# Down product and expert bias as three f16 products of halves, with the up product three experts ahead

**Trace summary.** One profiled execution on the slowest core, in us unless ns is written; L12 is line 12 of the kernel. 1 busy time (PEld: TensorE's weight loads), 2 busy tenths in 40 slices (PEclk: granted clock), 3 DMA queues, 4 the chain that ended last, 5 costly groups with the idle time before them and its releaser, 6 DMA issues.

```text
span 718.3 us, 17139 instructions
## 1 busy us (share of the span) xinstructions
PE 615.7 (86%) x5484; PEld 506.7 (71%) x5484; DVE 538.0 (75%) x1789; ACT 326.5 (45%) x821; POOL 441.9 (62%) x465
## 2 busy tenths in 40 slices
PE   2669558755067999999999999999999999999996
PEld 1321436644035888888898888888888888888873
DVE  8999987873645778877777777887777777788563
ACT  1582234433002444555555554455455555444563
POOL 6450088787577777776767666666666766676000
PEclk9765688997566999999999999999999999999999
DMA  9800011110133333333333333333333333333000
GB/s 259 268 1 0 3 45 42 51 42 29 28 103 104 105 113 113 112 111 96 111 103 103 88 103 96 103 96 103 103 96 103 103 99 92 92 108 104 9 9 12
DMA packets 45981, 62.15 MB, mean 87 GB/s; under 512 B 19939, under 2 KB 34872, under 8 KB 45944
## 3 DMA queue, kind: packets, MB, share of 16 engines
q0 software_dynamic: 18352, 46.26, 21.9%
q1 hardware_dynamic: 25778, 15.22, 7.5%
q10 hardware_dynamic: 1814, 0.20, 0.2%
HBM read 53.77 MB, written 7.89 MB: 86 GB/s over the span
## 4 chain that ended last, share of the span: by engine, by line
PE 69%; POOL 14%; DVE 8%; issue 5%; DMA 2%; ACT 1%; POOLq 0%; SPq 0%
PE py L1287 25%; PE ph L1278 18%; PE pagg L1213 15%; POOL rec_scratch L557 11%; DVE posf L749 3%; PE pagg L1225 3%; PE pmisc L1267 2%; POOL stage L582 2%; PE pmisc L1125 1%; PE pmisc L1258 1%; PE pagg L1233 1%; DMA stage<-h_scratch,gidx 1%; PE ptr L1251 1%; ACT wide L1096 1%; DVE w1p L722 1%
## 5 line engine op out<-in xcount | busy, mean ns | idle before, releaser
L582 POOL DMA_INDIRECT stage<-h_scratch,gidx x342 | 333.4, 975 | 142.4 <-issue 96.9
L1096 ACT ACTIVATE wide<-ph,b1T,fac 128x128 f32<-128x128 f32 (+1 forms) x400 | 157.9, 452 | 225.7 <-PE ph L1278 216.5
L1287 PE MATMUL py<-w2s,wide 128*128 128x256 f32 (+1 forms) x800 | 211.2, 387 | 3.5 <-ACT wide L1096 3.5
L1278 PEld LDWEIGHTS ph<-wide,w1p 128*128 128x128 f16 x2400 | 148.5, 98 | 30.2 <-ACT wide L1096 1.6
L1278 PE MATMUL ph<-wide,w1p 128*128 128x128 f16 (+1 forms) x2400 | 164.4, 218 | 0.0
L1213 PE MATMUL pagg<-stage 128*128 128x256 f16 x1026 | 152.4, 281 | 10.5 <-DMA stage<-h_scratch,gidx 9.7
L950 DVE SCALAR_TENSOR_TENSOR wide<-py,sm,wide 128x256 f32<-128x256 f32 (+1 forms) x200 | 96.0, 480 | 76.6 <-PE py L1287 75.1
L1287 PEld LDWEIGHTS py<-w2s,wide 128*128 128x128 f32 (+1 forms) x800 | 134.2, 188 | 20.2 <-ACT wide L1096 4.2
L1213 PEld LDWEIGHTS pagg<-stage 128*128 128x128 f16 x1026 | 106.8, 115 | 20.4 <-issue 11.7
L557 POOL DMA_INDIRECT rec_scratch<-cellrow,placeof x56 | 79.3, 1416 | 61.5 <-ACT cellrow L1027 44.8
L864 DVE TENSOR_TENSOR stage<-stage,recd 128x512 f16<-128x512 f16 x250 | 98.6, 420 | 2.4
(11 more groups left out here) (233 smaller groups left out, 709.9 us busy)
## 6 DMA issues: line engine op xcount, KB each, us to landing
stage<-h_scratch,gidx POOLq DMA_INDIRECT x342
xt<-in_x SPq DMA_DIRECT2D x1, 3072.0 KB
h_scratch<-hs SPq DMA_DIRECT2D x24, 128.0 KB, 1.7
out<-wide SPq DMA_DIRECT2D x24, 128.0 KB
w1s<-in_L_ffn_w SPq DMA_DIRECT2D x1, 2048.0 KB, 12.1
w2s<-in_L_ffn_w SPq DMA_DIRECT2D x1, 2048.0 KB, 11.5
rec_scratch<-w1p POOLq DMA_DIRECT2D x1, 929.0 KB, 9.1
rec_scratch<-cellrow,placeof POOLq DMA_INDIRECT x56
```

Source lines behind the costliest of these rows:

```text
L582: pool.indirect_dma_start(G[:, c, :, :].rearrange("p s d -> p (s d)"), None, h_dram[:, :], bass.IndirectOffsetOnAxis(ap=gidx[:, q, c:c + 1 ...
L1096: ins = a.activation(hT[:, e % 2, m, 0:tokens(b)], ph[e % 2][:, m * P:m * P + tokens(b)], ACT.Gelu, bias=b1T[:, e * KC + m:e * KC + m + 1] ...
L1278: ins = t.matmul(ph[e % 2][:, m * P:m * P + tokens(b)], lhsT=w1p[:, w, e, c, m * P:(m + 1) * P], rhs=x2p[:, q, r, c, 0:tokens(b)], start=( ...
L1287: ins = t.matmul(py[e % 2][0:tokens(b), 0:D], lhsT=hT[:, e % 2, m, 0:tokens(b)], rhs=w2s[:, e * KC + m, :], start=(m == 0), stop=(m == KC ...
```

**Starting point.**

| what | value |
|---|---|
| time, median of 3 runs (lowest to highest) | 723.91 us (722.63 to 725.91) |
| the profiled execution: its time / its span | 720.11 us / 718.3 us |
| granted TensorE clock over the span, share of full speed | 0.917 |
| PE busy | 615.7 us (86%) |
| DVE busy | 538.0 us (75%) |
| POOL busy | 441.9 us (62%) |
| ACT busy | 326.5 us (45%) |
| chain that ended last, by engine | PE 69%, POOL 14%, DVE 8%, issue 5% |
| chain that ended last, costliest lines | down product 25%, up product 18%, edge sums 15%, indirect stores 11% |

**Task.**

```python
# x: (3125, 256) f32; src, dst: 50000 edges, dst sorted; 8 experts of 256x256, two per token
h = layernorm(x) @ weight
x = x + segment_sum(edge_weight[:, None] * h[dst], src, 3125) + b
t = layernorm(x)
probs = softmax(t @ router_w.T); rw, re = top_k(probs, 2); rw = rw / rw.sum(-1)
combine = zeros((3125, 8)).at[rows, re].set(rw)
out = t
for e in range(8):
    hid = gelu(t @ w1[e] + b1[e])
    out = out + combine[:, e:e + 1] * (hid @ w2[e] + b2[e])
return x + out
```

**Change tried.** The hidden activations and `w2` are each scaled by a power of two and split into a high and a low f16 half. The down product is then the sum of three f16 products (high by high, low by high, high by low) instead of one f32 product. The scale of the activations comes from a bound made on the chip out of the sum of squares of `w1` and the sum of `b1`; ScalarE sums them, TensorE spreads them, and 13 small VectorE operations make the factors. For each expert of each block ScalarE writes the high half after the GELU and VectorE the low half; the down product waits for the low half. The experts' bias becomes two f16 products over a padded operand that holds both halves of the weights and of `b2`. The up product and the GELU run three experts ahead instead of two (`LA = 3`), the high half of `w1` is made four spans before the end of the sort, and the transposition of tokens stands ahead of the edge sum in its step. The semaphores, small tiles and setup loads are left out here.

```diff
+    E0, E1 = 64, 96
+    LA = 3
+    HB = 4
...
+        w2p = w1s[:, :, :].rearrange("p a n -> p (a n)").bitcast(f16).rearrange("p (s e c n) -> p s e c n", s=2, e=NE, c=KC)
...
+        b2p = sb("b2p", [P, 2, D], f16)
...
+        hp = xt[:, 0:HB, :].rearrange("p a d -> p (a d)").bitcast(f16).rearrange("p (a s c n) -> p a s c n", a=HB, s=2, c=KC)
+        sm = sb("sm", [P, 2, 128])
...
-        combT = slots_k[0:NE, 0:2 * P].rearrange("e (a n) -> e a n", a=2)
+        combT = sb("combT", [P, 2, P], f16)
...
+            def bounds():
+                dve.wait_ge(s_amaxT2, 1)
+                chain(v.reduce_max(amaxT2[:, :], pmisc[0:4, 0:P], AX.X))
+                v.tensor_scalar(amaxd2[:, :], ident[0:4, 0:4], amaxT2[:, :], None, ALU.mult).then_inc(s_amaxd2, 1)
+            def scales():
+                dve.wait_ge(s_amaxb2, 1)
+                chain(v.tensor_scalar(pw2[:, :], pmisc[:, P:P + 4], 1e-12, None, ALU.max))
+                chain(v.tensor_single_scalar(pw2[:, :].bitcast(i32), pw2[:, :].bitcast(i32), 0x7F800000, ALU.bitwise_and))
+                chain(v.tensor_single_scalar(root[:, :].bitcast(i32), pw2[:, 0:1].bitcast(i32), 1, ALU.arith_shift_right))
+                chain(v.tensor_scalar(root[:, :].bitcast(i32), root[:, :].bitcast(i32), 1.0, float(0x1FC00000), ALU.mult, ALU.add))
+                chain(v.tensor_scalar(root[:, :], root[:, :], 256.0, None, ALU.mult))
+                chain(v.scalar_tensor_tensor(root[:, :], pw2[:, 2:3], 2.0, root[:, :], ALU.mult, ALU.add))
+                chain(v.tensor_single_scalar(pw3[:, 0:1].bitcast(i32), root[:, :].bitcast(i32), 0x7F800000, ALU.bitwise_and))
+                chain(v.tensor_copy(pw3[:, 1:3], pw2[:, 1:4:2]))
+                chain(v.tensor_scalar(ipw3[:, :].bitcast(i32), pw3[:, :].bitcast(i32), -1.0, float(0x7F000000), ALU.mult, ALU.add))
+                chain(v.tensor_scalar(fac[:, 5:8], ipw3[:, :], 2.0 ** 14, None, ALU.mult))
+                chain(v.tensor_scalar(fac[:, 8:9], pw3[:, 0:1], pw3[:, 1:2], 2.0 ** -28, ALU.mult, ALU.mult))
+                chain(v.tensor_scalar(fac[:, 9:10], fac[:, 5:6], fac[:, 6:7], 2.0 ** 10, ALU.mult, ALU.mult))
+                v.tensor_scalar(fac[:, 10:11], pw3[:, 2:3], 2.0 ** -24, None, ALU.mult).then_inc(s_fac2, 1)
             lows = 0
             dve.wait_ge(s_const, 12)
             for n in range(NS):
                 batch(n)
+                if n == NS - 6:
+                    bounds()
+                elif n == NS - 2:
+                    scales()
                 for h in range(lows, min(LB, max(lows, 2 * n - 1))):
                     low_rows(h)
                     lows = h + 1
             dve.wait_ge(s_hi, 1)
             for e in range(NE):
                 v.tensor_tensor(w1p[:, 1, e, :, :], w1s[:, e * KC:(e + 1) * KC, :], w1p[:, 0, e, :, :], ALU.subtract).then_inc(s_split, 1)
+            dve.wait_ge(s_b2hi, 1)
+            v.scalar_tensor_tensor(b2p[E0:E0 + NE, 1, :], b2s[E0:E0 + NE, :], fac[E0:E0 + NE, 7:8], b2p[E0:E0 + NE, 0, :], ALU.mult, ALU.subtract).then_inc(s_b2lo, 1)
+            dve.wait_ge(s_hi2, 1)
+            for e in range(NE):
+                v.tensor_tensor(w2p[:, 1, e, :, :], w2s[:, e * KC:(e + 1) * KC, :], w2p[:, 0, e, :, :], ALU.subtract).then_inc(s_split2, 1)
...
-                rout(v.tensor_scalar(t[:, 32:34], t[:, 24:26], t[:, 6:7], None, ALU.mult))
+                rout(v.tensor_scalar(t[:, 32:34], t[:, 24:26], t[:, 6:7], fac[:, 8:9], ALU.mult, ALU.mult))
                 v.tensor_scalar(t[:, 40:48], iota_row[:, 0:NE], t[:, 4:5], t[:, 32:33], ALU.is_equal, ALU.mult)
                 rout(v.tensor_scalar(t[:, 48:56], iota_row[:, 0:NE], t[:, 5:6], t[:, 33:34], ALU.is_equal, ALU.mult))
-                v.tensor_tensor(t[:, 56:64], t[:, 40:48], t[:, 48:56], ALU.add).then_inc(s_comb, 1)
+                v.tensor_tensor(t[:, 64:128].rearrange("p (a n) -> p a n", a=2)[:, :, 0:NE], t[:, None, 40:48].to_broadcast([P, 2, NE]),
+                                t[:, None, 48:56].to_broadcast([P, 2, NE]), ALU.add).then_inc(s_comb, 1)
...
-                v.tensor_tensor(acc[:, q, :], acc[:, q, :], pmisc[:, 256:512], ALU.add).then_inc(s_yacc, 1)
+                v.scalar_tensor_tensor(acc[:, q, :], pmisc[:, 256:512], fac[:, 10:11], acc[:, q, :], ALU.mult, ALU.add).then_inc(s_yacc, 1)
+            def low_weights(b, q):
+                dve.wait_ge(s_cTc, b + 1)
+                v.scalar_tensor_tensor(combT[E1:E1 + NE, q, :], ptr[E1:E1 + NE, 256:256 + P], fac[E1:E1 + NE, 9:10], combT[E1:E1 + NE, q, :], ALU.mult, ALU.subtract)\
+                 .then_inc(s_cTlo, 1)
+            def low_hidden(b, e):
+                n = tokens(b)
+                dve.wait_ge(s_hhi, NE * b + e + 1)
+                v.scalar_tensor_tensor(hp[:, e % HB, 1, :, 0:n], hT[:, e % 2, :, 0:n], fac[:, 5:6], hp[:, e % HB, 0, :, 0:n],
+                                       ALU.mult, ALU.subtract).then_inc(s_hl, 1)
             def add_expert(b, q, e):
                 dve.wait_ge(s_y, NE * b + e + 1)
                 wait(dve, s_yacc, (NE + 1) * b + added(e))
                 n = tokens(b)
-                v.scalar_tensor_tensor(acc[0:n, q, :], py[e % 2][0:n, 0:D], sm[0:n, q, 56 + e:57 + e], acc[0:n, q, :],
+                v.scalar_tensor_tensor(acc[0:n, q, :], py[e % 2][0:n, 0:D], sm[0:n, q, 64 + e:65 + e], acc[0:n, q, :],
                                        ALU.mult, ALU.add).then_inc(s_yacc, 1)
...
+                    if exp and e + 2 < NE:
+                        low_hidden(b - 2, e + 2)
+                    if mid and e + 2 >= NE:
+                        low_hidden(b - 1, e + 2 - NE)
                     if exp:
                         add_expert(b - 2, q, e)
+                    if exp and e == 1:
+                        low_weights(b - 2, q)
                     if exp and e == 2:
                         add_bias(b - 2, q)
...
+            scrap = wide[:, 0:4, :, :].rearrange("p t a d -> p (t a d)").bitcast(f16)
+            act.wait_ge(s_w1sum, 1)
+            act.wait_ge(s_pads, 4)
+            a.activation(scrap, w1s[:, :, :].rearrange("p a n -> p (a n)"), ACT.Square, accum_out=amax2[:, 0:1]).then_inc(s_sums2, 1)
+            act.wait_ge(s_w2, 16)
+            act.wait_ge(s_sums2, 1)
+            a.activation(scrap, w2s[:, :, :].rearrange("p a n -> p (a n)"), ACT.Abs, accum_out=amax2[:, 1:2]).then_inc(s_sums2, 1)
+            act.wait_ge(s_w, 64)
+            act.wait_ge(s_sums2, 2)
+            a.activation(scrap[0:NE * KC, 0:P], b1n[:, :], ACT.Abs, accum_out=amax2[0:NE * KC, 2:3]).then_inc(s_sums2, 1)
+            act.wait_ge(s_sums2, 3)
+            a.activation(scrap[:, 0:D], b2s[:, :], ACT.Abs, accum_out=amax2[:, 3:4]).then_inc(s_sums2, 1)
...
+                if n == NS - 4:
+                    act.wait_ge(s_scaled, 1)
+                    act.wait_ge(s_where, 1)
+                    a.copy(w1p[:, 0, :, :, :].rearrange("p e c n -> p (e c) n"), w1s[:, :, :]).then_inc(s_hi, 1)
             cells_out(NS - 1, (NS - 1) % 2)
-            act.wait_ge(s_scaled, 1)
-            act.wait_ge(s_where, 1)
-            a.copy(w1p[:, 0, :, :, :].rearrange("p e c n -> p (e c) n"), w1s[:, :, :]).then_inc(s_hi, 1)
+            act.wait_ge(s_fac2, 1)
+            act.wait_ge(s_sums2, 4)
+            a.mul(w2s[:, :, :], w2s[:, :, :], fac[:, 6:7]).then_inc(s_scaled2, 1)
+            a.mul(b2p[:, 0, :], b2s[:, :], fac[:, 7:8]).then_inc(s_b2hi, 1)
+            act.wait_ge(s_split, NE)
+            act.wait_ge(s_scaled2, 1)
+            a.copy(w2p[:, 0, :, :, :].rearrange("p e c n -> p (e c) n"), w2s[:, :, :]).then_inc(s_hi2, 1)
...
-                a.copy(combT[:, q, :], ptr[0:NE, 256:256 + P]).then_inc(s_cTc, 1)
+                wait(act, s_yb, b - 1)
+                a.mul(combT[E0:P, q, :], ptr[E0:P, 256:256 + P], fac[E0:P, 9:10]).then_inc(s_cTc, 1)
             def hidden(b, e):
+                n = tokens(b)
                 act.wait_ge(s_h1, NE * b + e + 1)
-                wait(act, s_y, NE * b + e - 1)
+                wait(act, s_hl, NE * b + e - 1)
                 for m in range(KC):
-                    ins = a.activation(hT[:, e % 2, m, 0:tokens(b)], ph[e % 2][:, m * P:m * P + tokens(b)], ACT.Gelu,
+                    ins = a.activation(hT[:, e % 2, m, 0:n], ph[e % 2][:, m * P:m * P + n], ACT.Gelu,
                                        bias=b1T[:, e * KC + m:e * KC + m + 1], scale=fac[:, 3:4])
                 ins.then_inc(s_gelu, 1)
+                act.wait_ge(s_gelu, NE * b + e + 1)
+                wait(act, s_y, NE * b + e - HB + 1)
+                a.mul(hp[:, e % HB, 0, :, 0:n], hT[:, e % 2, :, 0:n], fac[:, 5:6]).then_inc(s_hhi, 1)
             def turn(b, q, agg, mid, exp):
                 for e in range(NE):
                         copy_tokens(b - 1, 1 - q)
                     if mid and e == 5:
                         copy_logits(b - 1, 1 - q)
-                    if exp and e + 2 < NE:
-                        hidden(b - 2, e + 2)
+                    if exp and e + LA < NE:
```

(89 more changed lines are left out.)

**Outcome.** Slower: a run takes 9.1% more time than it did.

The kernel with the change takes 789.01 us (median of 4 runs, 786.01 to 791.86), the kernel before 723.27 us beside it: ratio 1.0906, 95% interval 1.0851 to 1.0962. It is slower by 66 us. The forecast had the direction right and 735 us, far too little.

The account below looks back on a forecast made before the run. The prediction took VectorE to bound the kernel at 20.5 us a turn, 0.6 us more over 22 full turns: 724 + 13 - 5 (last two turns) + 3 (preparation) = 735 us, 80% range 715 to 750 us.

Parts of the forecast that it names:

- TensorE saves 1.8 us a turn and then needs 18.0 us: Down product: six f16 records instead of four f32 save about 0.2 us a step; TensorE alone then needs 18.0 us a turn.
- VectorE gets 2.9 to 3.6 us of work: VectorE's queue: eight low halves a turn, 2.7 to 3.4 us, plus 0.2 us for the weights' low half.
- VectorE then needs 20.0 to 20.7 us a turn: VectorE's turn: 15.4 us busy, 1.7 us latency that stays, 2.9 to 3.6 us new work; the bottleneck moves to VectorE.
- The exponentials come 0.3 us later: ScalarE's exponentials stand behind one more operation; the wait of 0.45 us for them probably grows by some 0.3 us.
- The end gives 5 us back: Last two turns, with little other VectorE work: TensorE's saving and the longer lead give back about 5 us.
- The preparation costs 3 us: Preparation of w2 and of the scales, mostly beside the indirect stores: +3 us.
- The rival, that the new operations fill VectorE's latencies (19.1 us a turn, 705 us): VectorE's 1.7 us of latency is filled by new operations: 19.1 us a turn, about 705 us; chance of over 0.5% faster 0.20.

**Why the prediction was wrong in size.**

**The main cause.** The change made TensorE's share of a turn cheaper and lengthened a loop that goes through VectorE, ScalarE and TensorE once a turn, until this loop and no longer TensorE set the pace. The loop holds one block's norm, its low half of the tokens (or its transposition and logits), the first up product and its GELU, the exponentials with a loading of ScalarE's function table before and behind them (1.28 us each), and the GELUs queued behind those; beside these, and a little shorter, run the probabilities and combine weights. VectorE's queue then leads to the next block's statistics and norm. A turn takes 22.74 us instead of 19.86 us, and 20 turns make 57.5 of the 66 us. With the low halves of the activations left out, everything else of the change in place, a turn took 20.49 us and the kernel 736.5 us (one run); so 2.25 of the 2.88 us a turn come from VectorE's low halves, by their work and by the waits on them. This agrees with their places: each low half starts the next operation 0.40 us later in VectorE's queue (one starts at 521.98 us, the operation behind it at 522.38 us), and six of the eight a turn stand inside the loop, 6 x 0.40 = 2.4 us. The weights' low half (0.36 us) stands in it too; with the bias product put back to f32 and this operation gone, the stretch from the combine weights to the next norm was 0.52 us shorter. That the order in the loop counts was shown by moving alone: with ScalarE's exponentials put ahead of the GELU of expert 0, and the low half of that expert behind the combine weights, the same work took 769.0 us instead of 789.0 us.

**TensorE saves 1.8 us a turn and then needs 18.0 us: nearly right.** TensorE's busy time was 18.3 us a turn without the low halves, against 19.86 us with f32.

**VectorE gets 2.9 to 3.6 us of work: right.** Its busy time went from 15.4 to 19.0 us a turn (0.835 x 22.74), the upper end. The low half takes 481 ns, where the forecast went by the 416 ns of the tokens' low half.

**VectorE then needs 20.0 to 20.7 us a turn, its busy time plus 1.7 us of its own latencies: this step failed.** It added busy time up over a turn, let only 1.7 us of the idle time stay, and took the 2.8 us in which VectorE had waited for the down product as room for the new operations. That wait did go (0.3 us in 200 us), but new waits took its place: within the turn VectorE is either nearly full (from the combine weights to the norm) or waits for the answer of the others (mostly just before the probabilities). In the kernel with the change it is idle for 3.75 us a turn, not 1.7: 33.0 us in 8.8 turns. 2.6 us of that is waiting for ScalarE: 23.2 us in 8.8 turns, for the high half and for the exponentials. The forecast's busy time, 19.0 us at its upper end, and the measured idle time make the measured turn: 19.0 + 3.75 = 22.75 us. With small operations in place of the low halves, and all waits kept, a turn still took 22.02 us; with the work kept and the waits taken away it took 22.07 us.

**The exponentials come 0.3 us later: too little.** VectorE's wait for them did grow by about that, from 0.45 to 0.8 us. But the wait is only what VectorE sees of it: the way from norm to probabilities grew by 1.2 us (9.06 against 7.90 us). The low half of the tokens, on which the up product of expert 0 waits, now stands behind three more low halves and comes 1.2 us later (4.35 us behind the norm, 3.15 before).

**The end gives 5 us back: wrong.** It lost 2.6 us more. Where the edge sums have ended, a turn took 18.5 us against 15.7 us; it is not TensorE that sets the pace there either, which is busy for 13.6 of the 18 us from 745 to 763 us.

**The preparation costs 3 us: wrong by little.** The first norm came at 220.8 us against 220.6.

**The rival, that the new operations fill VectorE's latencies (19.1 us a turn, 705 us): fell.** Its 19.1 us has no working of its own; VectorE's busy time and the new work, 15.4 + 3.6 us, make 19.0 us. VectorE's queue is worked off strictly in order. At 503.02 us it had waited 1.39 us for a high half, while the addition queued behind it had had its down product since 502.8 us. The Trainium skill, page "TensorE: Matmul & The Clock Gate", section "Architectural detail: the array is 16× 32×32, not 1× 128×128", says the same: ScalarE and VectorE are strict first in, first out.

**The longest new wait was not the cause.** TensorE waits 3 us a turn for the low half of the combine weights at the bias. With the bias product put back to f32 this wait was gone and the kernel took 791.9 us. TensorE waited 2.2 us for the norm instead. In 13 of 20 turns the lower clock followed (0.54 over 3.5 us in one of them), the way from transposition to logits took 4.1 to 4.5 us, and the turn 23.0 to 23.2 us; in the other seven these were 2.8 us and 22.0 us. So the 0.7 us a turn that came back was lost again to the clock, which now fell inside the loop. With the wait at the bias, the turns from 400 to 600 us took the same 22.7 to 22.8 us with and without the lower clock behind it.

What stays open: how the 0.63 us a turn that the change costs without the low halves of the activations divides. About 0.2 us of it is the lower clock in six of 20 turns, and 0.50 us lies between norm and probabilities, where ScalarE's scaling (0.51 us an expert) was added; but the scaling, the weights' low half, the two-part bias, the third expert ahead and the earlier transposition were not tried one by one. Open too is why the extra work and the extra waits alone cost nearly the same, and why the experiment that moved the exponentials gave back 0.79 us and not the 1.3 to 2.1 us that the loop had promised.

**What to carry to other kernels.**

When a change moves work from the engine that sets the pace to others, don't add up their busy time: find the loop that carries one iteration to the next through the engines' queues, and count what the new operations add between its marks. A new operation can cost its time wherever it stands in a queue ahead of an operation of that loop, even if the engine has idle time elsewhere in the turn. The longest wait of an engine with room to spare need not be the loss, and taking it away can move the engine's slow clock into the loop.

**What the runs showed of the hardware.**

- A wait of TensorE of 2.20 us was followed by 3.5 us at a granted clock of 0.54; one of 2.98 us by 3.9 us at 0.59. Not every such wait was: the lower level came behind 13 of 20 waits of 2.20 us, and behind six of nine of 2.98 us. In the kernel before, where TensorE never waited from 400 to 500 us, the clock was 1.00.
- A VectorE operation of two tensors of 128x256 with a factor from a tile took 476 to 481 ns, one with a constant factor (low half of the tokens) 416 ns. Cut down to 128x2, it still took 223 ns.
- ScalarE took 508 ns to scale 128x256 from f32 to f16 out of SBUF by a factor from a tile; the tokens' copy with a constant factor, out of PSUM, 396 to 413 ns.
- Going from GELU to the exponential and back cost ScalarE two loadings of its function table a turn, 1.28 us each, in every kernel here.
